# Batch statistics, similarities and the key lists of all four tile pairs move into the causal attention

## Chip, cores and metric

The kernel runs on the 8 cores of one Trainium2 chip. Each core computes the first layer for both batch elements, the second and third for its own one, and a quarter of that one's tokens in the last layer; there is no exchange between cores. The metric is the device time of the slowest core in microseconds: 1363.08 us, the median of three runs from 1360.7 to 1366.32.

## The reference, cut to what matters

Four layers follow each other, each with an attention and a feed-forward part. The change touches the second one (L1), whose feed-forward part is a product-key mixture of 1024 experts:

```
# every layer:  xn = layernorm(x);  x = x + attention(xn) * silu(feed_forward(xn))

# attention: 16 heads of width 8, causal, queries and keys with a GELU and rotations
xn -> q, k, v;   o = softmax(q k^T * 8^-0.5, causal) v;   s = o @ wo + bo
# product keys: 8 heads, 32 keys in each of 2 halves, 8 best
q   = batch_norm(xn @ w_q)                # statistics over all tokens
sim = einsum(q, keys)                     # tokens x 2 x 8 x 32
top, idx = top_k(sim, 8)                  # for each head and half
both = top[half 0] + top[half 1]          # 8 x 8 sums for each head
best, place = top_k(both, 8)              # 8 experts for each head
w   = softmax(best)
out = sum_e w_e * gelu(xn . down[e]) * up[e]
```

The queries of the experts come from the same normed input as the attention's, so both the statistics and the lists can be computed without the attention's result.

## The kernel before

Every engine has its own written-out instruction stream; the streams meet in semaphores only. Between stages stands a barrier for PE, ScalarE and VectorE. The stages in question are `a1_prep` (projections), `a1_post` (the causal attention with its output projection) and `f1` (the experts).

**The causal attention** (`tiled`, one function on each engine) works in four items of four heads. For each item PE writes raw scores into a ring of two places in PSUM, twenty units, and VectorE takes the maxima (L1699, L1705); at the end the maxima are transposed by PE (L798), ScalarE makes their upper part (`high`, L1343) and VectorE their lower (`low`, L1725), and SP copies both as additional rows under the queries. Only then come the 40 logit tiles of this item (L839): ScalarE exponentiates each (L1371), GpSimd clears what lies above the diagonal (`sieve`, L2200), and PE weighs the values (L868). The ring of item i+1 runs among the logits of item i, at places in a table `sent`: item 1's at logits 0 to 28, item 2's at 26 to 68, item 3's at 66 to 106. The logits are numbered through all items, 0 to 159. The ring of item 0 stands alone ahead of them; `between(k)` is called before each of its uses.

**Denominators.** For steps 0 to 2, SP gathers the sums, VectorE inverts them (`invert`, L1733), SP writes them out and reads them back spread over the partitions (`dens`), and VectorE multiplies (`even`, L685). Only one inversion has a place among the maxima (item 3, use 12). The rest is a loop behind all maxima, in which each step's inversion and DMA wait for the step before. Then the last step's outputs are multiplied (L1760) and PE projects (L902).

**The batch statistics** are in `statistics(k)`: covariance of the input (L1056) at uses 1 to 8, query products (L1065) at 9 and 11 with VectorE's products (L1934), variances (L1071) at 12 and 13, VectorE's scaling of the keys at 15, and the combined keys (L1079) behind the last use.

**The experts** (`f1`). Eight tiles of tokens are eight similarities (`similar`, L1111 and L1112), two tiles make a pair. VectorE works off the lists of a pair: 32 maxima of eight (L1961), 32 places (L1968), 16 maxima over the sums that GpSimd makes (L1974, L2221), 16 places (L1978), and some fifteen operations that turn these into expert codes and weights (`selection`, L1994 to L2036). PE transposes the codes (L1121), ScalarE copies them, VectorE makes one-hots (L2052 to L2057), PE spreads the weights with 768 small matmuls for a pair (L1138), VectorE multiplies these with the hidden values (L2065), and PE's up product (L1148) ends it. The order on VectorE is written out, with pair j+1's lists among the one-hots of pair j:

```python
best_keys(0); key_places(0); best_pairs(0); selection(0)
for j in range(PAIRS):
    best_keys(j + 1)
    middle_part(j)
    key_places(j + 1)
    low_part(j)
    for v in range(2):
        weighted(j - 1, v)
        one_hots(j, v)
    best_pairs(j + 1); selection(j + 1)
```

(the calls with j - 1 and j + 1 where these exist). PE begins the stage with similarities and sixteen down products (L1105) whose GELU ScalarE takes (L1522), and puts the transposition of pair j+1 into the middle of the second half of pair j's spread.

## Time and profile before

| | |
|---|---|
| median of three runs | 1363.08 us |
| profiled execution | 1360.28 us |
| its span, slowest core (7) | 1358.5 us |
| spans of the eight cores | 1345.4 to 1358.5 us |
| PE busy | 1001.3 us (74%) |
| VectorE busy | 766.8 us (56%) |
| ScalarE busy | 603.0 us (44%) |
| GpSimd busy | 244.5 us (18%) |

The span is the time from the first to the last instruction of a core, and the profiled execution's own time lies 1.8 us above it. No engine is full over the whole; the stages have different limits, so the shares say little about one stage. A timeline row gives start, busy time, engine, line, operation, shapes and count, and in brackets how long the engine stood idle before it and who released it. Neighbouring rows may overlap by a little, since operations are pipelined.

### The profile page before, as it was taken

The page shows a single profiled execution, that of the slowest core. Times are in us where ns is not written, and L with a number is a line of the kernel's source. Part 1 is how long each engine was busy: PE and PEld are TensorE (multiplying, and loading weights), DVE is VectorE, ACT ScalarE, POOL GpSimd, SP SyncE. Part 2 cuts the span into 40 slices and gives each one's busy share as a digit, 9 for nine tenths or more (in the row PEclk, how much of TensorE's full clock was granted, in tenths as well). Part 3 has the DMA queues.
Part 4 walks back from the last instruction along what each step waited for, and adds up shares of the span by engine and source line. Part 5 has one row for each costly group of instructions (what it writes and reads, how often), then busy time and mean ns, then how long its engine had stood idle before and what let it go on. Part 6 is the DMA issues. An engine that isn't in the chain of part 4 may idle for free. (4 is left out here: it accounts for less than half of the span.)

```text
span 1358.5 us, 25371 instructions; the slowest of 8 cores (1345.4 to 1358.5 us)
## 1 busy us (share of the span) xinstructions
PE 1001.3 (74%) x10126; PEld 544.9 (40%) x10126; DVE 766.8 (56%) x1540; ACT 603.0 (44%) x1450; POOL 244.5 (18%) x251
## 2 busy tenths in 40 slices
PE   5649895858958986895896589987755464479878
PEld 2336563336345333633532352322244451213347
DVE  2825440764855486485545567741899933567411
ACT  3325452555645455564545305675500004126764
POOL 4000022630710053071003002331120004000010
PEclk9869998989979998897998669999955567659989
DMA  3544421240340024034040330100000003210000
GB/s 96 151 107 129 113 63 47 54 120 11 80 127 2 0 78 121 11 76 108 10 142 0 95 69 2 25 18 34 0 3 3 3 3 138 76 30 17 10 17 4
DMA packets 45017, 74.47 MB, mean 55 GB/s; under 512 B 13147, under 2 KB 17412, under 8 KB 44132
## 3 DMA queue, kind: packets, MB, share of 16 engines
q1 hardware_dynamic: 44900, 72.85, 20.2%
q8 instruction: 80, 1.31, 0.4%
q14 instruction: 37, 0.30, 0.1%
HBM read 36.04 MB, written 11.72 MB: 35 GB/s over the span
## 5 line engine op out<-in xcount | busy, mean ns | idle before, releaser
L1371 ACT ACTIVATE arena<-psum 128x512 f32<-128x512 f32 (+4 forms) x416 | 205.6, 550 | 139.5 <-PE psum L844 69.0
L1705 DVE TENSOR_REDUCE m_part<-psum 128x2 f32<-128x1024 f32 (+1 forms) x128 | 145.6, 1184 | 41.2 <-PE psum L806 33.9
L839 PE MATMUL psum<-arena 128*128 128x256 bf16 (+3 forms) x736 | 137.4, 284 | 34.6 <-DMA arena<-arena 26.5
L2215 POOL TENSOR_TENSOR arena<-arena 128x512 f32<-128x512 f32 x64 | 107.9, 1700 | 256.6 <-DVE arena L1856 256.1
L868 PE MATMUL psum<-arena 128*32 128x256 f32 (+3 forms) x1472 | 103.4, 393 | 9.1 <-POOL arena L2200 5.3
L806 PE MATMUL psum<-arena 48*128 48x192 bf16 (+5 forms) x576 | 85.2, 340 | 33.3 <-DVE m_part L1705 13.7
L1312 ACT ACTIVATE arena<-psum,arena 128x128 f32<-128x128 f32 x256 | 91.5, 428 | 27.0 <-DVE arena L1671 27.0
L839 PEld LDWEIGHTS psum<-arena 128*128 128x128 bf16 x736 | 56.1, 100 | 113.0 <-ACT arena L1371 54.1
L1856 DVE SCALAR_TENSOR_TENSOR arena<-psum,arena 128x512 f32<-128x512 f32 x128 | 87.0, 744 | 14.2 <-ACT arena L1449 11.3
L1699 DVE TENSOR_REDUCE m_all<-psum 128x4 f32<-128x768 f32 (+1 forms) x64 | 58.3, 918 | 58.2 <-PE psum L817 58.1
L1138 PE MATMUL psum<-arena 64*128 64x8 bf16 x3072 | 45.4, 164 | 54.9 <-issue 33.5
L720 PE MATMUL psum<-arena 64*64 64x128 f32 x1024 | 48.0, 342 | 51.0 <-DMA arena<-arena 34.4
L685 POOL TENSOR_TENSOR arena<-arena 128x1024 f32<-128x1024 f32 (+1 forms) x13 | 20.7, 1601 | 359.9 <-DMA arena<-dens 359.9
L1668 DVE TENSOR_REDUCE arena<-psum 128x8 f32<-128x1024 f32 x32 | 39.2, 1224 | 63.0 <-PE psum L724 62.4
L1312 ACT ACTIVATION_READ_ACCUMULATOR arena<-psum,arena 128x1 f32 x256 | 67.5, 269 | 0.0
L1138 PEld LDWEIGHTS psum<-arena 64*128 64x128 bf16 x3072 | 43.4, 101 | 59.7 <-issue 59.7
L2200 POOL TENSOR_SCALAR_AFFINE_SELECT arena<-arena 128x128 f32<-128x128 f32 x128 | 36.2, 307 | 167.1 <-ACT arena L1371 166.9
L990 PE MATMUL psum<-hT,arena 128*128 128x512 f32 x128 | 60.5, 595 | 6.6 <-DVE hT L1804 5.0
L720 PEld LDWEIGHTS psum<-arena 64*64 64x64 f32 x1024 | 38.3, 172 | 61.7 <-issue 31.8
L806 PEld LDWEIGHTS psum<-arena 48*128 48x128 bf16 (+1 forms) x576 | 21.9, 95 | 88.2 <-DVE m_part L1705 37.0
L1449 ACT ACTIVATE arena<-psum 128x1024 f32<-128x1024 f32 x32 | 32.8, 1026 | 51.8 <-PE psum L990 51.8
L868 PEld LDWEIGHTS psum<-arena 128*32 128x32 f32 x1472 | 37.6, 110 | 41.4 <-ACT arena L1371 18.5
(267 smaller groups left out, 1872.6 us busy)
## 6 DMA issues: line engine op xcount, KB each, us to landing
arena<-arena SPq DMA_DIRECT2D x256, 64.0 KB, 2.0
arena<-parts SPq DMA_DIRECT2D x48, 192.0 KB
arena<-arena SPq DMA_DIRECT2D x60, 128.0 KB, 2.4
arena<-dens SPq DMA_DIRECT2D x10, 512.0 KB
arena<-in_f_w SPq DMA_DIRECT2D x2, 2048.0 KB
parts<-arena SPq DMA_DIRECT2D x5, 576.0 KB, 4.9
arena<-in_f_tab SPq DMA_DIRECT2D x1, 2048.0 KB
parts<-arena SPq DMA_DIRECT2D x10, 192.0 KB, 4.1
```

Of the source, the lines that this page charges most:

```text
L720: pe.matmul(dst[HALF * h:HALF * h + HALF, r * BL + g * P:r * BL + (g + 1) * P].rearrange("p (k x) -> p k x", k=2), BF.Q[rows, g, u * P + H ...
L806: mm = pe.matmul(dst[:, at:at + x1 - x0], B.Q[a.key_rows(h, False), slot, c, qt * P:(qt + 1) * P], keys_of(h, False, slot, c, slice(x0, x1 ...
L839: mm = pe.matmul(dst[:, at:at + q1 - q0], keys_of(r, True, slot, c, slice(kt * P, (kt + 1) * P)), B.Q[a.key_rows(r, True), slot, c, base + ...
L868: mm = pe.matmul(dst[r, q0:q1], B.V[:, b, g, kt, r], p, start=first and k == 0, stop=last and k == len(segs) - 1, skip_group_check=True)
L990: pe.matmul(bank[2 * (i % 2) + half], R[f"f0_qk{l}"][:, 2 * x + half, four * P:(four + 1) * P], hT[:, s], start=True, stop=True).then_inc( ...
L1138: mm = pe.matmul(bank[2 * v + u][:, s * KEY_LOW:(s + 1) * KEY_LOW], onea[r, v, t, :, e], onew[r, x, v, t, :, e], start=(x == 0), stop=(x = ...
L1312: act.activation(BF.P[:, u % 4, r, g, :], score_ring[u % 2][:, r * BL + g * P:r * BL + (g + 1) * P], ACT.Exp, bias=BF.low[:, u, r, g:g + 1 ...
L1371: act.activation(B.PT[:, n % 8, 0:cols], bank[a.logit_banks[n % len(a.logit_banks)]][:, 0:cols], ACT.Exp, scale=a.scale) \
L1699: dve.tensor_reduce(row.rearrange("p (c r) -> p r c", c=2) if a.parts == 1 else row[:, 0:4].rearrange("p (c r) -> p r c", c=2), score_ring ...
L1705: dve.tensor_reduce(row[:, h0:h1 + 1:h1 - h0], score_ring[r % 2].rearrange("p (r x) -> p r x", r=2)[:, :, 0:x1 - x0], AX_X, ALU.max).then_ ...
L1856: dve.scalar_tensor_tensor(out=into, in0=bank[2 * (i % 2) + half], scalar=V[:, 2 * x + half:2 * x + half + 1], in1=table, op0=ALU.mult, op ...
L2215: pool.tensor_tensor(by_cos[:, i % 2, half], by_cos[:, i % 2, half], by_sin[:, i % 2, half], op).then_inc(e["sum"].sem, 1)
```

## The change

The lists are cut into 12 parts for each pair, 48 in all (`EARLY` = 4 pairs). Parts 0 and 1 are 16 maxima each, 2 to 5 eight places each, 6 the maxima of the sums with a subtraction, 7 and 8 eight places each, 9 to 11 codes and weights. `list_places` gives 7 of them to item 0's ring (behind uses 8, 10, ... 20), 16 to the other rings (every fourth use), and the remaining 25 behind the last use. All statistics go to the first uses of item 0's ring and the eight similarities to its odd uses from 5 on. GpSimd's sums and doubled places, and ScalarE's exponentials of the scores, get places by logit number: sums at 0, 34, 113 and 137, doubled places at 0, 65, 121 and 145, exponentials behind logits 1, 80, 125 and 149. The expert stage begins with the transposition of pair 0's codes, and its loop has no lists. Buffers move: `sim` and `chosen` hold four pairs.

```diff
 KEY_HIGH, KEY_LOW = 4, 8
 CODES = KEY_HIGH * NK
+EARLY = 4
+PARTS = 12
 LOWEST = -3.0e38
...
+def list_places(a):
+    places, at, k = {}, {}, 0
+    sent = {use: n for n, uses in a.sent.items() for use in uses}
+    last = len(a.uses) - 1
+    for u, use in enumerate(a.uses):
+        if use[0] == 0 and use[1] >= 8 and use[1] % 2 == 0 or use[0] >= 1 and u % 4 == 1:
+            if k < EARLY * PARTS:
+                places[use] = k
+                at[k] = sent.get(use, 0)
+                k += 1
+    n, rest = sent[a.uses[-1]] + 2, EARLY * PARTS - k
+    for m in range(k, EARLY * PARTS):
+        at[m] = n + 2 * (m - k)
+    return places, range(k, EARLY * PARTS), at
+
...
+        c = Carver()
+        sim = c.f32(PAIRS * 1024).rearrange("p (s u n) -> p s u n", s=PAIRS, u=2)
+        comb = c.f32(1024).rearrange("p (g n) -> p g n", g=16)
+        oh8 = c.bf16(2048)
...
-        chosen = c.f32(2 * 384).rearrange("p (s y n) -> p s y n", s=2, y=3)
+        chosen = c.f32(PAIRS * 384).rearrange("p (s y n) -> p s y n", s=PAIRS, y=3)
...
             def statistics(k):
-                if 1 <= k <= TILES // 2:
-                    covariance(k - 1)
-                elif k in (9, 11):
-                    spread_queries(k - 9)
-                    spread_queries(k - 8)
-                elif k in (12, 13):
-                    variances(k - 12)
+                if k == 0:
+                    for n in range(TILES // 2):
+                        covariance(n)
+                    for n in range(BLOCKS):
+                        spread_queries(n)
+                elif k == 1:
+                    variances(0)
+                    variances(1)
+                elif k == 3:
+                    scaled_keys()
+                elif k >= 5 and k % 2 == 1 and (k - 5) // 2 < QT:
+                    similar((k - 5) // 2)
                 elif k == A1.ring:
-                    scaled_keys()
-                    pe.wait_ge(*PQ["wcs"](1))
+                    pe.wait_ge(*PK["tm"](QT))
...
-            pe.wait_ge(*PQ["kb"](1))
-            similar(0)
-            similar(1)
-            down_product(0)
-            down_product(1)
-            for k in range(2, SB * KEY_LOW):
+            turn_lists(0)
+            for k in range(SB * KEY_LOW):
                 down_product(k)
-                if k == 4:
-                    similar(2)
-                if k == 5:
-                    similar(3)
-            pe.wait_ge(*PK["gd"](SB * KEY_LOW))
-            turn_lists(0)
             for j in range(PAIRS):
                 if j >= 2:
                     up_product(j - 2)
-                if j + 2 < PAIRS:
-                    similar(2 * j + 4)
-                    similar(2 * j + 5)
                 for v in range(2):
                     spread(j, v)
             up_product(PAIRS - 2)
...
+                soft = {}
+                if softened:
+                    at = list_places(a)[2]
+                    soft = {at[j * PARTS + 7] + 1: j for j in range(EARLY)}
                 act.wait_ge(*e["parts"](16 * 6 * 2))
                 if a.batches > 1:
...
                                 high(a.high_after[n])
+                            if n in soft:
+                                softened(soft[n])
...
 
+
+            def early_lists():
+                statistics()
+                combined_keys()
+                for t in range(QT):
+                    act.wait_ge(*PK["sim"](t + 1))
+                    act.activation(sim[:, t // 2, t % 2, :], bank[4 + t % 2], ACT.Copy).then_inc(PK["tm"].sem, 1)
+
+
+            def softened(j):
+                act.wait_ge(*PK["sub"](j + 1))
+                act.activation(es8, es8, ACT.Exp).then_inc(PK["e8"].sem, 1)
+
             barrier(act, "a1_prep")
-            tiled(A1, ATT["a1"], B1, statistics, combined_keys)
+            tiled(A1, ATT["a1"], B1, early_lists, softened)
...
-                if k == 4:
-                    lists(2)
-                if k == 5:
-                    lists(3)
-                if k == 7:
-                    exp_and_log()
-                    softened(0)
             exp_and_log()
             for j in range(PAIRS):
                 if j >= 1:
-                    softened(j)
-                turned(j)
-                if j + 2 < PAIRS:
-                    lists(2 * j + 4)
-                    lists(2 * j + 5)
+                    turned(j)
+                if j + 1 >= EARLY and j + 1 < PAIRS:
+                    softened(j + 1)
                 if j >= 2:
                     result(j - 2)
             result(PAIRS - 2)
...
                         low(i)
                     else:
                         maximum(i, k)
+                    if (i, k) in places:
+                        beside(places[i, k])
                     if (i, k) in a.invert_at:
                         invert(a.invert_at[i, k])
                     if (i, k) in a.even_at:
                         even(dve, a, B, a.even_at[i, k])
+                for m in afterwards:
+                    beside(m)
                 for s in range(a.steps - 1):
                     if s >= len(a.invert_at):
                         invert(s)
...
             def statistics(k):
-                if k in (9, 11):
-                    products(k - 9)
-                    products(k - 8)
-                elif k == 15:
+                if k == 0:
+                    for n in range(BLOCKS):
+                        products(n)
+                elif k == 2:
...
+
+            def lists_part(m):
+                j, part = divmod(m, PARTS)
+                if part < 2:
+                    best_keys(j, 16 * part)
+                elif part < 6:
+                    key_places(j, 8 * (part - 2))
+                elif part == 6:
+                    best_pairs(j)
+                elif part < 9:
+                    pair_places(j, 8 * (part - 7))
+                elif part == 9:
+                    inverse_sum(j)
+                    first_marks(j)
+                elif part == 10:
+                    marked_keys(j)
+                else:
+                    chosen_codes(j)
+
+            tiled(A1, ATT["a1"], B1, statistics, lists_part)
+            post(A1, POST["a1"], B1)
+            barrier(dve, "a1_post")
+
+
...
-            best_keys(0)
-            key_places(0)
-            best_pairs(0)
-            selection(0)
             for j in range(PAIRS):
-                more = j + 1 < PAIRS
-                if more:
-                    best_keys(j + 1)
+                late = PARTS * (j + 1) if j + 1 >= EARLY and j + 1 < PAIRS else None
                 middle_part(j)
-                if more:
-                    key_places(j + 1)
                 low_part(j)
                 for v in range(2):
                     if j >= 1:
                         weighted(j - 1, v)
                     one_hots(j, v)
-                if more:
-                    best_pairs(j + 1)
-                    selection(j + 1)
+                    if late is not None:
+                        for m in range(late + v * PARTS // 2, late + (v + 1) * PARTS // 2):
+                            lists_part(m)
             for v in range(2):
                 weighted(PAIRS - 1, v)
             barrier(dve, "f1")
...
+            def pair_sums(j):
+                pool.wait_ge(*PK["top"](32 * j + 32))
+                if j == 0:
+                    pool.wait_ge(*PK["tm"](QT))
+                pool.tensor_tensor(comb.rearrange("p g (a b) -> p g a b", a=TOPK),
+                                   top[:, :, 0, :].unsqueeze(3).broadcast_to((P, 16, TOPK, TOPK)),
+                                   top[:, :, 1, :].unsqueeze(2).broadcast_to((P, 16, TOPK, TOPK)), ALU.add).then_inc(PK["comb"].sem, 1)
+
+
+            def doubled_places(j):
+                pool.wait_ge(*PK["idx"](32 * j + 32))
+                pool.tensor_copy(twice.rearrange("p (n e) -> p n e", e=2),
+                                 idx.rearrange("p g x r -> p (g x r)").unsqueeze(2).broadcast_to((P, 256, 2))).then_inc(PK["twice"].sem, 1)
+
+
             def sieve(a, e, B):
+                at = list_places(a)[2]
+                sums = {at[j * PARTS + 1] + (j > 0): j for j in range(EARLY)}
+                doubled = {at[j * PARTS + 5] + (j > 0): j for j in range(EARLY)}
                 for i, (s, qbs) in enumerate(a.items):
                     for q, (half, qb, segs, first, last) in enumerate(a.quads[qbs]):
                         for j in range(a.perbank):
                             n = (i * a.packs + q) * a.perbank + j
+                            if n in sums:
+                                pair_sums(sums[n])
+                            if n in doubled:
+                                doubled_places(doubled[n])
...
-            for j in range(PAIRS):
-                pool.wait_ge(*PK["top"](32 * j + 32))
-                pool.tensor_tensor(comb.rearrange("p g (a b) -> p g a b", a=TOPK),
-                                   top[:, :, 0, :].unsqueeze(3).broadcast_to((P, 16, TOPK, TOPK)),
-                                   top[:, :, 1, :].unsqueeze(2).broadcast_to((P, 16, TOPK, TOPK)), ALU.add).then_inc(PK["comb"].sem, 1)
-                pool.wait_ge(*PK["idx"](32 * j + 32))
-                pool.tensor_copy(twice.rearrange("p (n e) -> p n e", e=2),
-                                 idx.rearrange("p g x r -> p (g x r)").unsqueeze(2).broadcast_to((P, 256, 2))).then_inc(PK["twice"].sem, 1)
+            for j in range(EARLY, PAIRS):
+                pair_sums(j)
+                doubled_places(j)
```

## Rows read from the trace of the kernel before

**Rows 1.** The table of stretches: busy time by engine, TensorE's clock, DMA.

```profile
775.00:816.00 41.00, 34.88 (x182) 22.80 (x183) 24.91 (x28) 1.80 (x6) 0.00 (x0) 0.67 0.41 97
...
845.00:874.00 29.00, 28.07 (x219) 9.04 (x217) 21.79 (x23) 20.71 (x43) 8.69 (x32) 1.00 0.15 29
...
903.00:938.00 35.00, 26.08 (x198) 7.78 (x190) 3.50 (x4) 25.08 (x54) 14.18 (x47) 1.00 0.13 43
```

**Rows 2.** VectorE's timeline: the line `low` of items 0, 1 and 3.

```profile
808.11 0.28 DVE L1725 SCALAR_TENSOR_TENSOR arena<-psum,arena 32x128 bf16<-32x128 f32 x1 [0.86 <-ACT arena L1343]
...
844.43 0.28 DVE L1725 SCALAR_TENSOR_TENSOR arena<-psum,arena 32x128 bf16<-32x128 f32 x1 [2.29 <-ACT arena L1343]
...
902.67 0.28 DVE L1725 SCALAR_TENSOR_TENSOR arena<-psum,arena 32x128 bf16<-32x128 f32 x1 [3.03 <-ACT arena L1343]
```

**Rows 3.** VectorE's timeline in the last item: outputs of steps 0 and 2.

```profile
915.74 1.36 DVE L685 TENSOR_TENSOR arena<-arena 128x1024 f32<-128x1024 f32 x1 [12.79 <-DMA arena<-dens]
...
941.16 1.23 DVE L685 TENSOR_TENSOR arena<-arena 128x1024 f32<-128x1024 f32 x1 [10.07 <-DMA arena<-dens]
```

**Rows 4.** VectorE's timeline in the expert stage: lists of pair 0.

```profile
957.19 3.07 DVE L1961 MAX8 arena<-arena 128x8 f32<-128x32 f32 x32 [13.60 <-ACT arena L1517]
...
967.68 0.09 DVE L1978 MATCH_VALUE_LOAD arena<-arena 128x8 f32 x1
...
975.03 0.42 DVE L2021 TENSOR_TENSOR arena<-arena 128x512 bf16<-128x512 bf16 x1
...
977.35 3.07 DVE L1961 MAX8 arena<-arena 128x8 f32<-128x32 f32 x32
```

**Rows 5.** PE's timeline in the expert stage.

```profile
952.75 1.13 PE L1111 MATMUL psum<-arena,hT 128*128 128x512 f32 x2 [0.81 <-ACTq L510]
...
972.22 5.62 PE L1105 MATMUL psum<-xnT,arena 128*128 128x512 f32 x12 [2.41 <-ACT arena L1522]
...
992.30 2.30 PE L1138 MATMUL psum<-arena 64*128 64x8 bf16 x159 [9.80 <-DVE arena L2057]
995.70 1.89 PE L1138 MATMUL psum<-arena 64*128 64x8 bf16 x128 [1.10 <-issue]
...
1025.54 2.11 PE L1138 MATMUL psum<-arena 64*128 64x8 bf16 x146 [5.74 <-DVE arena L2057]
...
1084.03 5.17 PE L1148 MATMUL psum<-arena 128*128 128x256 f32 x16
1089.14 1.51 PE L1138 MATMUL psum<-arena 64*128 64x8 bf16 x105
...
1111.87 6.59 PE L1148 MATMUL psum<-arena 128*128 128x256 f32 x16
1119.03 3.69 PE L1148 MATMUL psum<-arena 128*128 128x256 f32 x16 [0.57 <-ACT hT L1542]
```

**Rows 6.** VectorE's timeline: the wide one-hots of pair 1.

```profile
1019.55 4.42 DVE L2052 TENSOR_TENSOR arena<-w_iota_kk,arena 128x8192 bf16<-128x8192 bf16 x1
...
1026.49 4.42 DVE L2052 TENSOR_TENSOR arena<-w_iota_kk,arena 128x8192 bf16<-128x8192 bf16 x1
```

**Rows 7.** PE's timeline in the opening of the causal attention.

```profile
775.03 0.40 PE L806 MATMUL psum<-arena 48*128 48x128 bf16 x4 [4.54 <-DMA arena<-parts]
...
775.76 1.06 PE L1056 MATMUL psum<-arena 128*128 128x128 f32 x4
...
794.56 3.57 PE L1071 MATMUL psum<-ones,arena 128*128 128x1 f32 x16
...
807.57 6.88 PE L1079 MATMUL psum<-arena 128*128 128x32 f32 x32
815.13 0.61 PE L839 MATMUL psum<-arena 128*128 128x512 bf16 x1 [0.69 <-ACT arena L1504]
```

**Rows 8.** GpSimd's timeline in the expert stage: sums and doubled places.

```profile
980.49 1.95 POOL L2221 TENSOR_TENSOR arena<-arena 128x1024 f32<-128x1024 f32 x1 [14.40 <-DVE arena L1961]
985.95 5.26 POOL L2225 CAST arena<-arena 128x512 bf16<-128x512 uint32 x1 [3.51 <-DVE arena L1968]
```

95 lines of the change are left out of this document (43 added, 52 removed).

## The prediction

> **What bounds the kernel now.** All times below are of the slowest core (7), whose span is 1358.5 us in a profiled execution of 1360.28 us; the median of the runs is 1363.08 us. I sum against 1360.3 and carry the difference over to the median at the end.
>
> I first read the table of stretches [rows 1]: each engine's busy time in one ring period of the causal attention and in its last item. In a ring period of 29 us PE is busy 28.1 us and VectorE 21.8 us, and neither can be filled without the other noticing, because the score ring has only two places. In the last item (903 to 938) ScalarE and PE work and VectorE is busy for 3.5 us of 35. That looks like room.
>
> Then VectorE's timeline. Each item's ring ends in `low` (L1725): it starts at 808.11 for item 0, at 844.43 for item 1 and at 902.67 for item 3 [rows 2], so the last two periods are 58.24 us, 29.1 each. Behind the last one VectorE stands still until 915.74, when it makes step 0's outputs even (L685), and step 2's follow at 941.16 [rows 3]. Between these two lie two inversions and two round trips of the denominators through SP's queue. The reader is to see that this is a serial chain of 25.4 us and not spare time: whatever VectorE does ahead of 915.74 and late moves its end, and the projections behind it.
>
> In the expert stage VectorE's timeline shows the lists of one tile pair: 957.19 to 977.35, 20.16 us [rows 4]. PE's timeline of the same stage [rows 5]: stage from 952.75, first spread matmuls (L1138) at 992.30, those of pair 1 at 1025.54 after 5.74 us of waiting for VectorE, those of pair 3 at 1089.14, the last up product from 1119.03 to 1122.72. Pairs 0 to 2 are thus paced by VectorE. The last pair, which has no lists beside it, shows PE's own pace: its six blocks of 128 matmuls take from 1089.14 to the up product's start at 1111.87, 22.7 us or 3.8 each; 159 matmuls without a gap took 2.30 us, and after them PE sat idle 1.10 us for no wait that the profile knows. VectorE's own cycle per half pair, one weighting and three one-hot steps, is 6.94 us, from 1019.55 to 1026.49 [rows 6].
>
> **The change, part by part.**
>
> *The expert stage loses its lists: -35 us.* Before, the first spread starts 39.5 us into the stage (992.30 - 952.75). Now the list transposition (0.9 us) is first, ScalarE turns them and loads its table, and then 16 down products follow. Six of these took 5.62 us [rows 5], 0.94 each; fourteen at this pace behind a start of 4.7 us give 18 us. VectorE makes pair 0's one-hots meanwhile. Gain 21.5. Pair 0 to pair 1 was 33.2 us. Now the transposition for pair 1 is issued after 4.5 blocks of 3.8, at 17.1; transposition, ScalarE's two copies and the two subtractions cost some 2.8; then 6.94 for weighting and one-hots: 26.9 or less, as PE's block is 3.4 at first (992.30 to 995.70): I take 26.4, gain 6.8. PE is free at about 23, so a wait of some 3.5 us remains; it is late next. From pair 1 to pair 3 were 63.6 us, now twice a spread of 22.8 plus transposition 0.9 and an up product of 5.2 (L1148, 1084.03), 57.6 together: gain 6.0. From the start of pair 3 on nothing changes. Sum 21.5 + 6.8 + 6.0 = 34.3, to which I add 0.5 for what PE runs gapless behind its wait: 34.8; bounds 31 and 41 (whether PE gets back in gapless matmuls what it waited).
>
> *The opening of the attention: +17 us.* PE now waits at ring use 0 for a DMA until 775.03 [rows 7], 4.5 us after its last value product. The covariance, 8 groups of 4 matmuls at 1.06 us there, goes ahead of the ring: 8 us, of which 4 fall into this wait, to 778.5. The four query products (0.94 each, as the down products) alternate with VectorE's four products and cannot overlap the ring any more, as VectorE does them ahead of its first maximum: 5 us, to 783.5. Variances: two halves, 3.57 us for one at its slow pace, 5.8 together: 789.3. Then logarithm, exponential, two VectorE multiplications behind maximum 1: 793. Scaled keys 6.88 (L1079), now in the ring's way at use 3 and no more behind it: 799.9. That leaves 17 ring uses of about 0.73 (775.03 to 775.76), 12.4 us, and eight similarities of two 1 us pairs (952.75: 1.13 for a pair with its tail), 16 us, on PE in the same order; VectorE beside them has 17 maxima and six list parts (some 8 of the 10.5 us from 957.19 to 967.68) [rows 4] and is not later. So 828.5; transposition, `high` and `low` 1.7, rows' DMAs some 2: first logits at 832, where it was 815.13. Bounds +10 (PE at the faster level; it was granted 0.67 of the clock in 775 to 816 [rows 1], a mixture of 1.2 and 2.4 GHz, and has more to do now) and +26 (all eight similarities at twice their length).
>
> *The rings of items 1 to 3: +13 us.* Of the 48 parts 7 go into the opening, 16 between the maxima (one every fourth use), and 25 behind them. The 16 are parts 7 to 22: the rest of pair 0, 977.35 - 967.68 = 9.7, and pair 1 without its last part, 20.2 - 2.3: 27.5 us [rows 4]. VectorE's period becomes 21.8 + 9.2 = 31.0 and has a wait for `high` in it (2.29 us ahead of 844.43) [rows 2] which no part fills. 31.0 + 2.3 = 33.3, against 29.1: 4.2 three times, 12.7. Lower bound: the parts fill the present idle time and only 31.0 - 29.1 remains, 3 times: +6. Upper: each part delays PE by its whole length less half of the idle time, 27.5 - 10: +18.
>
> *New waits in GpSimd's and ScalarE's queues: +3 us.* The pair sums (1.95 us) [rows 8] stand ahead of the sieve at logits 0, 34, 113 and 137 and wait for maxima that VectorE has just begun; behind them wait selects, and PE's weighing for these. ScalarE's exponentials of the scores (logits 1, 80, 125, 149) stand between the attention's own, with all following ones behind. At logit 34 VectorE needs 1.2 + 1.5 us, GpSimd 2, and the weighing comes four logits (2.9 us) later: 2 us of stall; another at 113. In the last item a stall costs nothing, since VectorE is the later one (below). Bounds 0 and 10.
>
> *The last item: +30 us.* The 25 parts, 2.3 + 2 x 20.16 = 42.6 us, all stand ahead of step 0's even (the loop over `afterwards` is ahead of `invert` and `even`). Now even 0 starts 13.07 us after the last `low` (915.74 - 902.67), waiting for a DMA that is landed long before in the new order. After it nothing is shorter: even, invert, write back, spread, twice, 25.4 us. So 42.6 + 0.3 - 13.1 = +29.8, with 0 to 2 more for a wait for sums or exponentials. Their cover, the 35 us of the last item, ends with ScalarE's last exponential; VectorE ends later than that, and behind it the chain of DMAs has none.
>
> Sum: -34.8 + 17 + 12.7 + 3 + 29.8 = +27.7. On the profiled execution 1388; on the median 1363.1 + 27.7 = 1390.8.
>
> **The rivals.**
>
> A, *the idle time takes the parts*: opening +12, rings +5, no new stalls, tail +30, expert stage -37: +10, 1373 us. For it: VectorE has 7 us idle per period. Against it: PE is busy 28 of 29, and with two ring places it can't run ahead.
>
> B, *queues block each other*: opening +20, rings +20, waits +10, tail +32, stage -34: +48, 1411 us. For it: a cast of GpSimd took 5.26 us while VectorE ran its bf16 one-hots [rows 8], and bf16 marks are now made beside the sieve's selects. The Trainium skill, page "SBUF — State Buffer", section "SBUF: two separate sides", states that VectorE and GpSimd share a pair of ports as an exclusive lock, held for a whole instruction. The row agrees. Against B: the marks of a pair are short (1.2 us at most), and the parts' places leave some logits between.
>
> C, *the other side: PE's gaps between blocks vanish*. Place: the spread of the expert stage. If the gap behind each block came from what VectorE did in that stage and not from PE itself, 768 matmuls would take 768 x 2.30/159 = 11.1 us and not 22.8, and VectorE's 2 x 6.94 with some 4 us for the turned lists would pace the stage: 18.4 per pair. First spread at 18, pair 3's at 73, its last half at 85, the end 11.3 after (weighting and up products): 96 and not 135 us. The expert stage then gives 74 and the whole is -11: 1352 us. It decides from a block of about 2.6 us downwards. Against it: the last pair had no lists beside it and kept 3.8 per block. The Trainium skill, "Runtime: NRT & Kernel Launch", section "Instruction fetch mechanics", has instructions streamed in blocks of 256 with the crossing "mostly hidden"; by that rule C's stage is what remains once waits are gone. The trace speaks against it: 1.10 us idle after 159 matmuls that followed 9.8 us of waiting.
>
> **How the numbers follow.** Forecast 0.57 (its own range 1379 to 1402), A 0.17, B 0.16, C 0.06, others 0.04. The predicted time is 1391. The range 1370 to 1409 leaves out C, the lower third of A and half of B. About 0.5% is what a measurement of this kernel can tell: faster than 1356 has 0.07, within it 0.08 (A's lower end and C's upper), slower 0.85.
>
> **What would show it.** First logits (L839) about 17 us later; three ring periods of some 33 us, the first the longest, and PE waiting for the maxima more than now; parts standing behind the last `low` for about 43 us, then even 0, and even 2 some 25 us later; PE almost idle there for 30 us. The expert stage about 135 us with PE's spread at 3.8 per block and no wait of ScalarE for lists. The prediction is wrong if even 0 comes within 20 us of the last `low`, if the blocks shrink, or if the rings stay at 29 us.

## The result and the profile after

The changed kernel took 1381.45 us (median of 4 runs, 1376.92 to 1420.84) against 1364.7 us (4 runs) of the kernel before: a ratio of 1.0117 with a 95% interval of 1.0073 to 1.016. It is 1.2% slower; forecast were 1391 and a chance of 0.85 for slower. Medians here are of all runs, while ratios leave out those in which the clock of one die was lower and the time some per cent longer, as in the one of 1420.84 us. The profiled execution took 1376.92 us with a span of 1375.1 us on its slowest core, 6.

To compare, I cut the span at the same instructions in both kernels and take the median over the eight cores. One caution comes first: the value products, ahead of everything that the change touches, begin at 753 to 782 us depending on core and run, with the same instructions before them. So most readings below rest on the lengths of stretches from there on. Up to the expert stage these agree within 2 us between most cores (on two cores of the kernel before, at a lower granted clock, the rings took 96 and 97 us and not 87); the expert stage of the changed kernel took 122.8 to 127.8.

| stretch, us | before | after | difference | forecast |
|---|---|---|---|---|
| up to the first value product | 765.1 | 760.4 | -4.7 | 0 |
| from there to the first logits | 48.7 | 63.8 | +15.1 | +17 |
| rings of items 1 to 3, to the last `low` | 87.3 | 107.4 | +20.1 | +12.7 and +3 |
| last `low` to even 0 | 12.4 | 44.5 | +32.1 | +29.8 |
| even 0 to even 2 and the projections | 27.3 | 25.6 | -1.7 | 0 |
| expert stage, first instruction to the last up product | 168.0 | 125.1 | -42.9 | -34.8 |
| what stands between and behind | 244.4 | 243.0 | -1.4 | 0 |

PE's timeline of the opening, kernel after, core 6 (start, length, engine, line; in brackets the idle time before and what ended it):

```profile
762.82 6.45 PE L1077 MATMUL psum<-arena 128*128 128x128 f32 x32
769.64 4.03 PE L1086 MATMUL psum<-arena 128*128 128x512 f32 x8 [0.37 <-ACT arena L1514]
774.45 3.73 PE L1092 MATMUL psum<-ones,arena 128*128 128x1 f32 x32 [0.24 <-DVE arena L1949]
781.08 7.03 PE L1100 MATMUL psum<-arena 128*128 128x32 f32 x32 [1.36 <-DVE arena L1960]
789.53 2.02 PE L1111 MATMUL psum<-arena,hT 128*128 128x512 f32 x2
...
818.18 0.27 PE L819 MATMUL psum<-w_ident,m_all 128*32 128x128 f32 x1 [3.27 <-DVE m_all L1727]
823.93 0.63 PE L860 MATMUL psum<-arena 128*128 128x512 bf16 x1
```

The covariance (L1077), query products, variances and scaled keys (L1100) stand in a row, then the eight similarities among ring uses; in [rows 7] the ring was under way from 775.03. On core 6 the value products began at 759.1. Counted from there the scaled keys were done at +29.0 us (the forecast's 799.9 stands 33.2 behind that point on its core) and the first logits came at +64.8 (forecast +65.3). The granted clock rose here too: from the first value product to the first logits it was 0.61 to 0.64 on the cores of the kernel before and 0.79 or 0.80 on those of the changed one.

VectorE's timeline, same kernel and core, at the last `low` (L1736) and the evens (L706):

```profile
859.73 0.28 DVE L1736 SCALAR_TENSOR_TENSOR arena<-psum,arena 32x128 bf16<-32x128 f32 x1 [1.99 <-ACT arena L1358]
...
930.92 0.28 DVE L1736 SCALAR_TENSOR_TENSOR arena<-psum,arena 32x128 bf16<-32x128 f32 x1 [3.34 <-ACT arena L1358]
...
975.02 0.49 DVE L2047 SCALAR_TENSOR_TENSOR arena<-arena 128x128 f32<-128x128 f32 x2
975.43 1.22 DVE L706 TENSOR_TENSOR arena<-arena 128x1024 f32<-128x1024 f32 x1
...
987.02 1.23 DVE L706 TENSOR_TENSOR arena<-arena 128x1024 f32<-128x1024 f32 x1 [9.91 <-DMA arena<-dens]
...
999.47 1.23 DVE L706 TENSOR_TENSOR arena<-arena 128x1024 f32<-128x1024 f32 x1 [10.76 <-DMA arena<-dens]
```

From 930.92 to 975.43 VectorE makes lists without a pause: 44.5 us, where in [rows 2] and [rows 3] 13.1 us lie between `low` and even 0, spent on waiting for a DMA. The last part ends and even 0 begins. Then come the two round trips, as before: 24.0 us to even 2, in which VectorE idles 20.7 us. The table of stretches says the same for all engines (busy us, TensorE's clock, DMA share, GB/s):

```profile
931.00:971.00 40.00, 29.12 (x170) 7.63 (x169) 38.82 (x324) 24.81 (x54) 20.21 (x47) 0.81 0.05 16
971.00:1001.00 30.00, 6.25 (x29) 2.04 (x29) 9.09 (x16) 3.44 (x6) 3.10 (x6) 0.59 0.11 37
```

VectorE is busy 38.82 us of the 40 in which it was nearly idle in [rows 1], and in the next 30 us no engine is busy for 10.

PE's timeline in the expert stage, same core:

```profile
1012.25 0.55 PE L1149 MATMUL psum<-w_ident,arena 128*128 128x128 f32 x3 [0.81 <-ACTq L531]
...
1016.17 12.87 PE L1140 MATMUL psum<-xnT,arena 128*128 128x512 f32 x28 [1.66 <-ACT arena L1547]
1028.97 2.06 PE L1166 MATMUL psum<-arena 64*128 64x8 bf16 x151
...
1054.76 2.19 PE L1166 MATMUL psum<-arena 64*128 64x8 bf16 x146 [4.78 <-issue]
...
1103.58 6.71 PE L1176 MATMUL psum<-arena 128*128 128x256 f32 x16
1110.22 3.10 PE L1166 MATMUL psum<-arena 64*128 64x8 bf16 x233
1114.98 1.87 PE L1166 MATMUL psum<-arena 64*128 64x8 bf16 x128 [1.66 <-issue]
1119.00 1.86 PE L1166 MATMUL psum<-arena 64*128 64x8 bf16 x127 [2.15 <-issue]
...
1136.40 3.69 PE L1176 MATMUL psum<-arena 128*128 128x256 f32 x16 [0.56 <-ACT hT L1562]
```

First spread 16.7 us into the stage (39.5 in [rows 5]); pair 0 to pair 1 25.8; pair 1 to pair 3 55.5; pair 3 to the end 29.9 (33.6 in [rows 5]). The profile calls all of PE's idle time among the spreads "issue". One such gap stands behind every 128 small matmuls or so. The 4.78 us ahead of pair 1 are something else, as VectorE's timeline shows:

```profile
1053.56 1.09 DVE L2102 TENSOR_TENSOR arena<-arena 128x512 bf16<-128x512 bf16 x3
```

PE starts at 1054.76, 0.11 us behind the last of these one-hots, so in part it waits for VectorE there, as the forecast had it (3.5 us). Behind an up product of 6.71 us, 233 of them pass without a gap.

### The profile page after: what moved, and what is told of

The parts are those of the page before. It is cut to its first block and busy times, and to the rows that moved or that the text cites. A ratio compares the mean times of both kernels' runs of the same rounds, so it can differ in the third digit from the quotient of the medians.

```text
span 1375.1 us, 25351 instructions; the slowest of 8 cores (1365.4 to 1375.1 us)
## 1 busy us (share of the span) xinstructions
PE 1008.2 (73%) x10114; PEld 540.3 (39%) x10126; DVE 765.2 (56%) x1540; ACT 599.1 (44%) x1448; POOL 243.9 (18%) x251
## 5 line engine op out<-in xcount | busy, mean ns | idle before, releaser
L860 PE MATMUL psum<-arena 128*128 128x192 bf16 (+4 forms) x724 | 137.9, 289 | 25.8 <-DMA arena<-arena 18.2
L889 PE MATMUL psum<-arena 128*32 128x256 f32 (+3 forms) x1472 | 110.6, 415 | 17.0 <-POOL arena L2259 13.3
L741 PE MATMUL psum<-arena 64*64 64x128 f32 x1024 | 48.1, 342 | 54.9 <-DMA arena<-arena 33.6
L1710 DVE TENSOR_REDUCE m_all<-psum 128x4 f32<-128x768 f32 (+1 forms) x64 | 58.3, 918 | 47.9 <-PE psum L838 47.7
L706 POOL TENSOR_TENSOR arena<-arena 128x1024 f32<-128x1024 f32 (+1 forms) x13 | 20.7, 1606 | 351.0 <-DMA arena<-dens 351.0
L1011 PE MATMUL psum<-hT,arena 128*128 128x512 f32 x128 | 63.7, 622 | 6.6 <-DVE hT L1819 5.0
L2220 POOL MEMSET arena<- 128x6144 f32 (+1 forms) x3 | 20.8, 6926 | 268.7 <-PEq L531 268.4
```

The costliest lines, as they stand in the source:

```text
L741: pe.matmul(dst[HALF * h:HALF * h + HALF, r * BL + g * P:r * BL + (g + 1) * P].rearrange("p (k x) -> p k x", k=2), BF.Q[rows, g, u * P + H ...
L860: mm = pe.matmul(dst[:, at:at + q1 - q0], keys_of(r, True, slot, c, slice(kt * P, (kt + 1) * P)), B.Q[a.key_rows(r, True), slot, c, base + ...
L889: mm = pe.matmul(dst[r, q0:q1], B.V[:, b, g, kt, r], p, start=first and k == 0, stop=last and k == len(segs) - 1, skip_group_check=True)
L1011: pe.matmul(bank[2 * (i % 2) + half], R[f"f0_qk{l}"][:, 2 * x + half, four * P:(four + 1) * P], hT[:, s], start=True, stop=True).then_inc( ...
L1710: dve.tensor_reduce(row.rearrange("p (c r) -> p r c", c=2) if a.parts == 1 else row[:, 0:4].rearrange("p (c r) -> p r c", c=2), score_ring ...
```

## The experiments

Theory S, which I took into them: a list part costs little where VectorE waits for a chain that other engines set (last item, expert stage), most of its length where PE and VectorE share the two-place ring, and all of it where it stands at the head of the serial chain behind the last `low`. The rivals are named run by run.

### The parts among the evens

```
-                for m in afterwards:
-                    beside(m)
+                    cut = (0, 8, 16, 25)
+                    for s in range(a.steps - 1):
+                        for m in afterwards[cut[s]:cut[s + 1]]:
+                            beside(m)
+                        even(dve, a, B, s)
+                        if s + 1 < a.steps - 1:
+                            invert(s + 1)
```

> The changed kernel with one edit: the 25 parts behind the last `low` no longer stand all ahead of step 0's even. 8 parts, even 0, inversion 1, 8 parts, even 1, inversion 2, 9 parts, even 2. Theory S (the parts lengthen a serial chain, and the chain's own round trips of the denominators leave VectorE idle): from the last `low` to even 2 are 44.5 + 23.6 = 68.1 us now, in which VectorE has some 43 us of parts and 5 of evens and inversions; with the parts in the idle time it takes about 49, so 19 us less and a median of 1362. Rival Q (the round trips wait in queues behind the pair sums and exponentials, which now stand later against them): the chain grows by what the parts ahead of it shrink, 68 becomes 60 or more, the median 1373 or more.

Last `low` to even 2: 47.3 us against 68.1, where about 49 were expected. The projections began 5.2 us behind even 2 and not 2.0, so up to them it is 52.4 against 70.1, between 52 and 54 on every core, 17.7 less. The run gave 1376.35 us (10 runs), 1.0068 of the kernel before [1.0017, 1.0119]; this median moved less than the stretch, in a run whose value products began 10 us later than in the profile of after. On core 2 even 0 stood at 939.81 and even 1 at 955.66, so each leg is now as long as its parts. Q falls.

### Three pairs in the attention

```
-EARLY = 4
+EARLY = 3
-                late = PARTS * (j + 1) if j + 1 >= EARLY and j + 1 < PAIRS else None
...
+                if j == 0:
+                    for m in range(PARTS * EARLY, PARTS * PAIRS):
+                        lists_part(m)
```

> The changed kernel with only the first three pairs' lists in the attention: 36 parts, so 13 and not 25 behind the last `low`, these placed among the evens (7, even 0, inversion 1, 6, even 1, inversion 2, even 2). Pair 3's 12 parts come on VectorE behind pair 0's one-hot steps, its exponential on ScalarE ahead of its first turned list. Theory S: 13 parts are 22 us, which fit nearly into the 36 us that lay between the last `low` and even 2 before the change, so this stretch goes from 68 to 36-38 us; in the expert stage VectorE stands idle 20.6 us ahead of pair 1's weighting, and 20 us of parts cost 2 there at most. Median about 1351, 30 less than the changed kernel and faster than the one before by 1%. Rival Q: the last item isn't paced by VectorE alone, 68 goes to 50 at best: 1365. Rival E (the idle time of the expert stage is filled already by what the marks and the table load need): pair 0 to pair 1 grows by 8 or more: 1359.

1361.15 us (10 runs), 0.9946 [0.9906, 0.9987]. The expert stage took 124.4 us against 125.1: 20 us of lists cost nothing there (pair 0 to pair 1 25.2 on every core), so E falls. Last `low` to even 2 took 39.1 us (36 to 38 expected, 68.1 in the changed kernel), but the projections began only 5.7 us behind even 2, where it is 2.0 otherwise: 44.8 in all, 25.3 less than the changed kernel. Ahead of even 2 VectorE waited 9.8 us for the denominators (core 2), so it isn't the late one any more; PE's own last item had grown. Q holds for these 5 us (the last experiment shows what is in them).

### No part among the maxima

```
-        if use[0] == 0 and use[1] >= 8 and use[1] % 2 == 0 or use[0] >= 1 and u % 4 == 1:
+        if u < 0:
...
-        at[m] = n + 2 * (m - k)
+        at[m] = n + (m - k)
```

> The changed kernel with no list part among the maxima: all 48 stand behind the last `low`. Opening, banks, buffers, and the expert stage as in the changed kernel. Theory V (the three ring periods grew by what VectorE does in them): from first logits to the last `low` 107.4 goes back to the 87-89 us of the kernel before, the opening loses 2 of its 63.8 us as PE paces it, and the tail from the last `low` to even 0 is 48 parts of 1.73, 83 instead of 44.5 us: median 1381.5 - 19 - 2 + 38.5 = 1399. Rival O (the opening's new work or the moved buffers are what slows the rings, not the parts): the periods stay at 35 or so, median 1415 or more. Rival P (the seven parts in the opening cost PE their whole length there): the opening shrinks by 8-12 us, median about 1391.

VectorE's `low` of items 0 to 3 on core 2:

```profile
827.38 0.28 DVE L1736 SCALAR_TENSOR_TENSOR arena<-psum,arena 32x128 bf16<-32x128 f32 x1 [0.75 <-ACT arena L1358]
860.28 0.28 DVE L1736 SCALAR_TENSOR_TENSOR arena<-psum,arena 32x128 bf16<-32x128 f32 x1 [2.29 <-ACT arena L1358]
889.36 0.28 DVE L1736 SCALAR_TENSOR_TENSOR arena<-psum,arena 32x128 bf16<-32x128 f32 x1 [2.39 <-ACT arena L1358]
918.50 0.28 DVE L1736 SCALAR_TENSOR_TENSOR arena<-psum,arena 32x128 bf16<-32x128 f32 x1 [3.03 <-ACT arena L1358]
```

Periods 32.9, 29.1, 29.1: the last two are the figure of [rows 2] to a tenth. First logits to last `low` 87.3 us in the median. Two cores had a lower granted clock in the rings (0.81 and not 1.00 in the second), a second period of 33.1 us and not 29.1, and 65.5 and 66.6 us of opening (clock 0.66), where the other six had 58.3 to 60.2 (0.78 or 0.79). V holds and O falls: new buffers, banks and opening leave the rings as they were, and all of the +20.1 us is the 16 parts with what they make other engines do. Their VectorE time is 27.5 us, so each costs 1.26 us of its 1.7. The opening took 59.3 us in the median and not 63.8: the seven parts there cost 4.5 us (I expected 2, P 8 to 12), the rest of it 10.6. Even 0 came 81 us behind the last `low`, where 83 were expected. The median was 1411.1 us (6 runs, beside 1368.7 of the kernel before), later than the 1399 expected; its runs go from 1402.1 to 1423.3, and no ratio is given. The profiled one, 1402.1 us, is near the expectation. The reading rests on the stretches.

### Pair 1's sums six logits later

```
-                sums = {at[j * PARTS + 1] + (j > 0): j for j in range(EARLY)}
-                doubled = {at[j * PARTS + 5] + (j > 0): j for j in range(EARLY)}
+                sums = {at[j * PARTS + 1] + (7 if j == 1 else j > 0): j for j in range(EARLY)}
+                doubled = {at[j * PARTS + 5] + (7 if j == 1 else j > 0): j for j in range(EARLY)}
```

> The changed kernel with pair 1's sums and doubled places on GpSimd six logits later (logits 41 and 71 and not 34... and 65), so that they don't stand ahead of selects while VectorE still makes what they wait for. Nothing else moves. The parts among the maxima cost 20.3 us over the three ring periods (107.4 us with them, 87.0 without), where their VectorE time less its idle time made 12.7, and 3 for waits in the queues. Theory V (VectorE's time and the two-place ring make all of it): periods 40.8, 35.9, 34.8 stay within 1 us, the median at 1381. Rival Q (a large part is GpSimd's queue): the first two periods shrink by 3 to 5 us together, the median to 1377.

GpSimd's waits in the rings of the changed kernel, core 2 (total, times, longest):

```profile
POOL arena L2259 <- ACT arena L1388: 72.9, 39, 20.9
POOL arena L2239 <- DVE arena L1978: 12.6, 1, 12.6
PE psum L889 <- POOL arena L2259: 3.8, 3, 2.8
```

and with the sums later, same core:

```profile
POOL arena L2259 <- ACT arena L1388: 85.2, 44, 21.8
PE psum L889 <- POOL arena L2259: 1.2, 2, 0.6
```

In the changed kernel GpSimd stands 12.6 us in one wait, `doubled_places` for VectorE's key places, with selects queued behind it, and PE then waits 3.8 us for selects. With six logits more (the sums at logit 40) the wait of 12.6 us is gone and PE's is 1.2 us, as in the kernel before. The periods were 40.9, 31.4, 35.6 against 40.8, 35.9, 34.8: the second lost 4.5, the third gained 0.8 back, and from the first logits to the last `low` 3.4 us less remain (104.0). So 2.6 (by PE's waits) to 3.4 (by the stretch) of the 20.1 us are GpSimd's queue (forecast 3), and some 17 are left for VectorE's time in the ring (forecast 12.7, upper bound 18). Both theories are half right. The split isn't sharp, as the granted clock moved too: in the second period it was 0.91 to 0.95 in the changed kernel and 1.00 with the sums later, in the third 0.93 to 1.00 and 0.93 to 0.95. The changed kernel's third period was 34.4 us on cores at 1.00 and 35.6 on cores at 0.93. The median, 1385.6 us (4 runs; 1.018 [1.013, 1.0229] beside 1366.3 of the kernel before), can't resolve 3 us; the attribution rests on the stretches (second period 31.4 us and third 35.6 on each of the eight cores, the first 40.7 to 40.9 on five and 43.2 or 43.3 on three).

### A third of the spread matmuls

```
-                        for x in range(3):
+                        for x in range(1):
```

> The changed kernel with a third of the spread matmuls: 256 a pair and not 768. It leaves out the middle and low parts of the weights, so the sum of three parts becomes its high part alone; VectorE, ScalarE and GpSimd do all they did. Theory F (the stage is bound by the number of PE's small load and matmul pairs and the gaps between blocks of 128 of them): the stage shrinks from 124 us to VectorE's own pace, 16.7 + 3 x 18.4 + some 16 to 24 at the end = 88 to 95, the median to 1345-1352. Rival W (VectorE's marks, the turned lists and waits between engines pace it): the stage stays over 115, the median over 1372.

1351.8 us (5 runs), 0.9835 [0.9748, 0.9922], 30 less than the changed kernel. The stage took 85.7 us (125.1 in the changed kernel), a little under the 88 expected: 16.7 to the first spread, then 13.3, 17.5 and 17.5 between pairs, 20.7 from pair 3 to the end. PE in pair 1 and 2, core 1:

```profile
1038.12 1.92 PE L1166 MATMUL psum<-arena 64*128 64x8 bf16 x128 [7.78 <-DVE arena L2102]
...
1062.59 1.02 PE L1166 MATMUL psum<-arena 64*128 64x8 bf16 x64 [2.77 <-DVE arena L2102]
```

PE now waits for VectorE's one-hots in each of these pairs, and from pair 1 on the pairs come 17.5 us apart on every core; with the full number it waits for them ahead of pair 1 only. So the 768 small matmuls of a pair set the stage, and W falls. It leaves open whether their number counts or a fixed gap behind every 128.

### PE's gaps filled with other matmuls

```
+                    if i == 0 and s == 0:
+                        pe.wait_ge(*PK["gd"](SB * KEY_LOW))
+                    if s % 8 == 4:
+                        pe.matmul(bank[4], R["f1_down"][:, 0, :], xnT[:, blk(0)], start=True, stop=True)
```

> The changed kernel with one more matmul of 128x512 f32 after every 96th... to be exact one ahead of every eighth step (48 small matmuls) of each spread half: 8 a half, 64 in all. Their result is read by nothing, and no part of the computation is left out. 28 such matmuls took 12.87 us in the down products, 0.46 each, so PE has 29.4 us more of matmuls in the stage. Theory F (the small load and matmul pairs come no faster than 128 in 3.45 to 4 us, whatever PE does meanwhile, so work put among them falls into the time in which PE waits for instructions, 1.6 to 2.1 us a block, 24 blocks): the stage goes from 124 to 125-130 us, the idle time before spread matmuls shrinks by what was added; median 1382-1387. Rival G (the gap stands behind each block of 128 whatever it took): the stage grows by the whole 29 us, median 1410.

I mis-sized the filler: the 28 entries of the down products are 14 matmuls (an f32 one has two entries), 0.92 us each, so 64 fillers are 59 us and more, not 29. What they did, PE on core 1 in pair 0 and in pair 1:

```profile
1050.26 1.12 PE L1165 MATMUL psum<-xnT,arena 128*128 128x512 f32 x2
1051.32 0.77 PE L1170 MATMUL psum<-arena 64*128 64x8 bf16 x48
...
1083.10 2.07 PE L1165 MATMUL psum<-xnT,arena 128*128 128x512 f32 x2
1085.11 0.81 PE L1170 MATMUL psum<-arena 64*128 64x8 bf16 x48
```

and the table of stretches for it (PE busy is the second number, the clock the third from the end), the last line for the whole stage:

```profile
1035.00:1060.00 25.00, 25.00 (x704) 14.01 (x703) 3.17 (x4) 1.10 (x4) 0.00 (x0) 1.00 0.02 4
1060.00:1070.00 10.00, 8.43 (x201) 4.48 (x200) 9.97 (x8) 0.00 (x0) 0.00 (x0) 0.81 0.01 3
1070.00:1110.00 40.00, 40.00 (x683) 18.22 (x682) 10.17 (x14) 0.86 (x3) 0.00 (x0) 0.50 0.01 2
1110.00:1140.00 30.00, 30.00 (x765) 17.43 (x765) 9.66 (x9) 1.24 (x4) 0.00 (x0) 0.99 0.01 3
1015.00:1181.00 166.00, 160.61 (x3308) 85.42 (x3307) 57.80 (x56) 17.30 (x34) 0.00 (x0) 0.87 0.01 3
```

The changed kernel on the same core, its whole stage and 40 us of its spreads:

```profile
1010.61:1133.93 123.32, 83.28 (x3180) 66.00 (x3180) 57.70 (x56) 16.62 (x33) 0.00 (x0) 0.67 0.01 3
1035.00:1075.00 40.00, 23.01 (x1244) 21.01 (x1238) 20.04 (x18) 1.72 (x6) 0.00 (x0) 0.50 0.02 4
```

PE is busy for 25.00 us of 25.00: not one gap is left, though the same small matmuls are issued. Pair 0 got 16 fillers of 1.06 us, 17.0 us. From its first to its last small matmul it took 19.4 us in the changed kernel, 7.3 of them gaps, and 28.8 here: the gaps are gone and the fillers cost 9.4 us. (From pair 0's start to pair 1's it is 24.7 against 30.4, 5.7 more, as part of PE's wait for VectorE ahead of pair 1 was filled too.) A gap that belonged to each block would still stand, so G falls. What fits is a supply limit: small load and matmul pairs arrive no faster than 128 in about 3.45 to 4 us, and anything slow in between lets the supply run ahead. The median, 1427.8 us (4 runs), ratio 1.0507 [1.0443, 1.057], is later than either number, because the filler was twice its estimate. The granted clock moved between its two levels (2.4 and 1.2 GHz): it was 1.00 in the first stretch, fell behind one in which PE had its first pause since the spreads began (1.57 us ahead of pair 1), was 0.50 for some 40 us, and came back while PE worked without a pause. At 0.50 a filler with what it holds up takes 2.01 us (1083.10 to 1085.11) and not 1.06. Yet over the stage it is 0.87, where the changed kernel, with its gaps, has 0.67 on this core and 0.50 for these 40 us of its spreads. So the filled stage had more clock, not less. Even so the stage grew by 41 us only, to 166, with 64 x 1.06 = 68 us of work added at the faster level alone.

In the changed kernel the stage's traffic on the instruction queue fits this:

```profile
q8 instruction: 24, 0.39, 1.4%
```

24 packets of 16 KB in the 120 us of the stage, and 4 x 768 small matmuls are 24 blocks of 128 loads and 128 matmuls. The Trainium skill, page "Runtime: NRT & Kernel Launch", section "Instruction fetch mechanics", has each engine's instructions streamed in blocks of 16 KB, 256 instructions. The count of packets and the place of the gaps agree with that; its "mostly hidden" for the crossing does not hold here, where 1.6 to 2.15 us of idle time stand behind 1.87 us of work.

### Two pairs in the attention, none in the rings

The version to which the others point. 7 parts in the opening, none in the rings, 17 in the last item, and 24 in the expert stage:

```
-EARLY = 4
+EARLY = 2
-        if use[0] == 0 and use[1] >= 8 and use[1] % 2 == 0 or use[0] >= 1 and u % 4 == 1:
+        if use[0] == 0 and use[1] >= 8 and use[1] % 2 == 0:
...
+                    cut = (0, 6, 12, 17)
...
+                parts = {0: range(2 * PARTS, 3 * PARTS), 1: range(3 * PARTS, 3 * PARTS + 6), 2: range(3 * PARTS + 6, 4 * PARTS)}
+                for m in parts.get(j, ()):
+                    lists_part(m)
```

> The changed kernel with only pairs 0 and 1 in the attention: 7 parts in the opening, none among the maxima of items 1 to 3, 17 behind the last `low`, placed among the evens (6, even 0, inversion 1, 6, even 1, inversion 2, 5, even 2); GpSimd's and ScalarE's list steps moved later with them. In the expert stage pair 2's 12 parts stand behind pair 0's one-hot steps, pair 3's first six behind pair 1's and its last six behind pair 2's. Theory S (what counts is where VectorE has idle time behind a chain that another engine sets: the last item and the expert stage have it, the rings don't): ring periods as in the run without parts among the maxima (33 + 29.1 + 29.1, 20 us less than the changed kernel), last `low` to projections 40 to 42 us against 70.1, expert stage 124 + 2. Sum 1381.5 - 20 - 29 + 2 = 1334, some 2.3% under the kernel before. Rival Q (in the run with three pairs the last item took 44.8 and not 39.7 us, as PE waits for selects behind GpSimd's sums wherever these stand): 1339 or more. Rival E (the expert stage's idle time is not there twice: pair 3's lists end behind PE's transposition for it): the stage grows by 8 to 15 us, 1342 to 1348.

1349.5 us (7 runs), 0.987 of the kernel before [0.9829, 0.9912]: faster than both. By stretches: rings 87.9 us against 107.4 (19.5 less; 20 expected); expert stage 128 against 125 (+3; 2 expected, so E falls); last `low` to projections 45.6 against 70.1 (24.5 less, where 28 to 30 were expected: Q holds for 4 to 6 us, as in the run with three pairs). Counted from the first value product to the end, the median core took 568 us, the kernel before 588 and the changed kernel 610. The median time is 15 us above the 1334 expected. In the profiled execution the value products began at 772.8 and not 760 to 765, which would be most of it; for the other runs no trace tells where they began.

Where Q's part lies, GpSimd on core 1, the kernel with two pairs:

```profile
920.92 4.39 POOL L2268 TENSOR_SCALAR_AFFINE_SELECT arena<-arena 128x128 f32<-128x128 f32 x6 [0.53 <-ACT arena L1389]
...
932.59 1.94 POOL L2241 TENSOR_TENSOR arena<-arena 128x1024 f32<-128x1024 f32 x1 [1.09 <-DVE arena L1981]
934.49 1.76 POOL L2268 TENSOR_SCALAR_AFFINE_SELECT arena<-arena 128x128 f32<-128x128 f32 x7
```

and the same core's VectorE and PE:

```profile
920.94 1.18 DVE L2019 TENSOR_TENSOR arena<-w_iota_ri,arena 128x2048 bf16<-128x2048 bf16 x1
...
922.34 1.30 DVE L2032 TENSOR_TENSOR arena<-arena 128x2048 bf16<-128x2048 bf16 x1
923.67 0.69 DVE L2036 TENSOR_TENSOR arena<-arena 128x1024 bf16<-128x1024 bf16 x1
...
925.45 1.08 PE L890 MATMUL psum<-arena 128*32 128x256 f32 x8 [1.45 <-POOL arena L2268]
...
935.66 1.94 PE L890 MATMUL psum<-arena 128*32 128x384 f32 x16 [2.79 <-POOL arena L2268]
```

Seven selects take 1.76 us, 0.25 each; six that run beside VectorE's bf16 marks take 4.39, 0.73 each. And the sum of pair 1, 1.94 us behind a wait of 1.09, holds the selects until 934.49, for which PE waits 2.79. In all PE waited 7.5 us for selects in this last item, and 3.1 in the kernel before. These waits are only half of what PE's last item grew by. From the last `low` to its last weighing, core 1 with two pairs and core 1 of the kernel before:

```profile
916.57:958.54 41.97, 30.77 (x198) 8.23 (x190) 34.59 (x217) 25.88 (x56) 19.66 (x50) 0.84 0.11 41
904.01:938.36 34.35, 26.38 (x197) 7.71 (x189) 3.77 (x5) 25.35 (x54) 14.33 (x48) 1.00 0.13 39
```

PE's waits for selects grew by 4.4 us, and its busy time for the same matmuls by 4.4 too, at a granted clock of 0.84 and not 1.00 (other waits shrank by 1). That bf16 work of VectorE stretches what GpSimd does beside it was rival B's mechanism. It is there, with a few microseconds for its price.

## Why the prediction was right, and where its steps missed

The direction and its cause held: the expert stage gives about 43 us, and opening, rings and the head of the last chain take 66. The forecast total was +27.7; the stretches that the change touches gave +22.7 (the table without its first and last row). That is nearer than the steps deserve: 8 us too little gain in the expert stage and 4 us too little cost in the rings partly cancel. The measured medians lie 16.8 apart, and the profiled spans of the median cores 16.2; there the rest is mostly the 4.7 us by which the profile of after came earlier to the opening, which the change doesn't touch. Step by step:

- *Expert stage*: mis-sized, -42.9 for -34.8, beyond my bound of 41. By medians over the cores: the first spread comes 22.8 us earlier (forecast 21.5), pair 0 to 1 gains 8.5 (6.8), pair 1 to 3 10.5 (6.0: 53.3 us where I had 57.6), pair 3 to the end 1.3 (0). The 33.6 us of [rows 5] for the last of these is the longest of the eight cores, whose median is 31.3; it became 30.0. The failed step is the fixed 3.8 us per block of 128, summed with the up product and the transposition as if they stood one behind the other. The filled kernel fits a supply limit instead, by which what PE does between the small matmuls is partly free: behind 6.71 us of up product 233 pass at 13 ns each. My 0.5 us for "what PE runs gapless behind its wait" had the mechanism with a tenth of its size.
- *Opening*: +15.1 for +17, right in sum partly by luck, not in its terms. The seven parts, which I held for free beside PE, cost 4.5. The rest, 10.6, is near my lower bound of +10, which had the faster clock as its condition, and the granted clock did rise, from about 0.63 to 0.79. Two cores of the run without parts among the maxima, where it was 0.66, needed 5 to 8 us more than the other six, which had 0.78 or 0.79.
- *Rings*: +20.1 for 12.7 + 3. The queue term holds (2.6 to 3.4 by the run with later sums; the wait is GpSimd's for VectorE with selects behind, though for pair 1's key places and not for the sums at logit 34). The term of 12.7 was mis-sized, 17: the reasoning "period = VectorE's busy time plus the wait for `high`" leaves out that a part which delays one maximum also stalls PE, as the ring holds two places. PE's waits for VectorE in the rings went from 3.6 to 15.4 us. A part of the 17 goes with the granted clock, which was 1.00 in the second period of the kernel before (on six cores) and 0.91 or 0.95 in the changed one: that period took 36.4 us on the cores at 0.91 and 35.3 on those at 0.95, from which I estimate 34 at 1.00, some 2 us less than its median. My upper bound, a part's length less half of the idle time, came nearer.
- *Last item*: +30.4 from last `low` to the projections for +29.8, and 44.5 us against 42.9 to 44.9. Right; the round trips behind it took 23.6 us where I kept 25.4.
- *Rival A* falls: 16 parts cost 20 us in the rings, not 5. *Rival B*'s two mechanisms are in the traces, its queue waits at about 3 us and not 10, the shared port at less than the 4.4 us of PE's waits for selects above. Its +20 for the rings was nearer than my 12.7 all the same. *Rival C* falls as a forecast, as the stage keeps 3.45 to 4 us per block; but the gaps do go when PE has other work between, which I had taken for impossible after seeing 1.10 us of idle time behind 159 matmuls that followed a wait. That row fits a supply limit too, if the supply runs ahead by a limited amount only.

What stays open: how far the supply runs ahead, and why a block's period is 3.45 us at one time and 4.0 at another with no other difference in the timeline (the granted clock is 0.50 at both); what sets the clock; and why the value products end up to 20 us apart between cores and runs.

## What to carry to other kernels

Before moving work into an engine's idle time, ask who ends that idle time. Behind the last `low` VectorE waited for a chain of round trips that begins with VectorE itself; 25 parts took 44.5 us at the head of that chain, 32 more than the wait that they replaced. Laid between its links they cost 13 us, and 12 parts in a stage that PE sets cost nothing. And where a helper engine such as GpSimd waits in order for the moved work, place its step several uses late: a wait of 12.6 us there cost about 3 us of the rings.

## What the runs showed of the hardware

- Small load and matmul pairs (64x8 bf16) run at 13 to 15 ns each when PE has them, but over many blocks come only 128 in 3.45 to 4.0 us; a larger matmul of 1.06 us among every 48 of them made PE's idle time vanish (25.00 of 25.00 us busy). I had expected the gap to be a fixed cost.
- Filling PE's gaps did not cost clock. Over the expert stage the granted clock was 0.87 with PE busy 161 of 166 us, and 0.67 with PE busy 83 of 123 us (core 1); it was 0.50 throughout 40 us in which PE was busy for 23. It also fell to 0.50 in the filled kernel, behind a pause of 1.57 us, and came back while PE worked on without one.
- Seven of GpSimd's selects of 128x128 f32 took 1.76 us, 0.25 each, and six beside VectorE's bf16 marks 4.39, 0.73 each. The Trainium skill, page "SBUF — State Buffer", section "SBUF: two separate sides", has the two engines share a port pair under an exclusive lock; the rows agree.
